# A two-layer graph network on one core: second-layer sums in a buffer of their own, another order of the gathers, a ring of 12 tiles, and empty slots not fetched

## What was changed

The second layer's sums get a buffer of their own (`agg`), so a second-layer unit waits for `y` of its columns `c` and for its own slots, no longer for `y` of its rows. `ys` is added to the sums once, ahead of the last eight second-layer units. The order of the units is planned in steps of one tile: seven steps of GpSimd's time per unit. The ring has 12 buffers in place of 16. The slots that hold no entry get the column number 16384, which the gathers' new bounds check leaves out; the gathered buffers are zeroed once at the start.

```diff
-RING = 16
+RING = 12
-LAG = 2
-START = 18
+START = 144
+BATCH = 7
...
-    second = sorted(((t, c, h) for t in range(4) for c in range(NCLS) for h in range(2)),
-                    key=lambda u: (max(u[0], u[1]), u[1] == 3, u))
...
+    whole = [(t, c, h) for t in range(4) for c in range(NCLS) for h in range(2)]
+    first, second, now = list(whole), list(whole), START
+    order, first_plan, second_plan, y_at = [], [], [], {}
+    columns_at = lambda t, c: 16 * (8 * t + 2 * c + 2) + 11
     while first or second:
+        ready = []
+        if first:
+            t, c, h = first[0]
+            at = max(now, columns_at(t, c))
+            if len(first_plan) >= 3:
+                at = max(at, first_plan[-3][3] + 10)
+            ready.append((at, 0, 0, first[0]))
+        for t, c, h in second:
+            if c in y_at:
+                at = max(now, columns_at(t, c), y_at[c])
+                if len(second_plan) >= 3:
+                    at = max(at, second_plan[-3][3] + 5)
+                ready.append((at, 1, c, (t, c, h)))
+        at, layer, _, unit = min(ready)
+        now = at + BATCH
+        plan = second_plan if layer else first_plan
+        k0 = 8 * max(-(-(now + 2) // 8), plan[-1][3] // 8 + 1 if plan else 0)
+        plan.append((*unit, k0))
+        order.append((layer + 1, *unit))
+        (second if layer else first).remove(unit)
+        if not layer and unit[1:] == (NCLS - 1, 1):
+            y_at[unit[0]] = k0 + 13 + 17
+    return order, first_plan, second_plan
...
+        agg = sb("second_sums", [P, NT, D])
-        agg = ring[:, RING // 2:RING // 2 + NT * D // SEC, :].rearrange("p a (t d) -> p (a t) d", d=D)
...
-                        V.tensor_scalar(columns[:, u * UNIT:(u + 1) * UNIT], slot_ps[:, 0:UNIT], base + 2 * SEC - 1,
-                                        None, ALU.min).then_inc(S["columns_ready"], 1)
-                        then(V.tensor_tensor(shared[:], biti[:, 0, :], biti[:, 1, :], ALU.min))
+                        V.tensor_tensor(shared[:], biti[:, 0, :], biti[:, 1, :], ALU.min)
+                        then(V.tensor_tensor(empty[:], biti[:, 0, :], biti[:, 1, :], ALU.max))
                         V.tensor_reduce(over[:, u:u + 1], shared[:], AX.X, ALU.max)
+                        then(V.tensor_scalar(empty[:], empty[:], 0.0, float(2 * N), ALU.is_equal, ALU.mult))
+                        V.scalar_tensor_tensor(out=columns[:, u * UNIT:(u + 1) * UNIT], in0=slot_ps[:, 0:UNIT],
+                                               scalar=base + 2 * SEC - 1, in1=empty[:], op0=ALU.min, op1=ALU.max)\
+                            .then_inc(S["columns_ready"], 1)
...
                         if b == LATE[0]:
                             set_flag()
                             then(V.memset(wide_a[:], 0.0))
+                            then(V.tensor_tensor(agg[:], agg[:], ys[:], ALU.add))
-                        rows = ys[:, 16 * t + CT * h:16 * t + CT * h + CT, :]
+                        rows = agg[:, 16 * t + CT * h:16 * t + CT * h + CT, :]
...
+                nc.gpsimd.memset(gat[:, 2], 0.0)
+                nc.gpsimd.memset(ygat[:], 0.0).then_inc(gather_cleared, 1)
...
                             nc.gpsimd.indirect_dma_start(gat[:, j % 3, u, :], None, table[:, :],
-                                                         bass.IndirectOffsetOnAxis(columns[:, at + u:at + u + 1], 0))\
+                                                         bass.IndirectOffsetOnAxis(columns[:, at + u:at + u + 1], 0),
+                                                         bounds_check=N - 1, oob_is_err=False)\
...
-                        known = ytable[0:16 * P * (max(t, c) + 1), :]
-                        pool.wait_ge(S["y_written"], 32 * (max(t, c) + 1))
+                        known = ytable[0:16 * P * (c + 1), :]
+                        pool.wait_ge(S["columns_ready"], t * NCLS + c + 1)
+                        pool.wait_ge(S["y_written"], 32 * (c + 1))
```

More of the change, by code:

```diff
@@ L82, in schedule @@
 def schedule():
-    first = [(t, c, h) for t in range(4) for c in range(NCLS) for h in range(2)]
-    second = sorted(((t, c, h) for t in range(4) for c in range(NCLS) for h in range(2)),
-                    key=lambda u: (max(u[0], u[1]), u[1] == 3, u))
-    y_at, order, slot = {}, [], START
+    whole = [(t, c, h) for t in range(4) for c in range(NCLS) for h in range(2)]
+    first, second, now = list(whole), list(whole), START
+    order, first_plan, second_plan, y_at = [], [], [], {}
+    columns_at = lambda t, c: 16 * (8 * t + 2 * c + 2) + 11
     while first or second:
[L93 to L106, removed]
+        ready = []
[21 more added lines that the diff above has]
+    return order, first_plan, second_plan
 def graph_layers(nc, x, adj, W0, b0, scale0, Wq, bq, scale_q, Wk, bk, scale_k, att_bias, att_scale,
@@ L118, in graph_layers @@
     assert NS == NC == 8 and D == 64 and ST == NCLS == 4
-    order = schedule()
-    first_plan = [(t, c, h, (s + LAG) * 8) for layer, t, c, h, s in order if layer == 1]
-    second_plan = [(t, c, h, (s + LAG) * 8) for layer, t, c, h, s in order if layer == 2]
+    order, first_plan, second_plan = schedule()
     NB = len(first_plan)
@@ L171, in graph_layers @@
         shared = sb("slot_of_both", [P, UNIT])
+        empty = sb("column_if_empty", [P, UNIT])
         over = sb("overflow", [P, UNITS])
@@ L251, in graph_layers @@
         S = {k: sem(k) for k in names}
+        gather_cleared = sem("gather_cleared")
         gathered = [sem(f"gathered_{i}") for i in range(3)]
@@ L853, in second_step @@
                             then(V.memset(wide_a[:], 0.0))
+                            then(V.tensor_tensor(agg[:], agg[:], ys[:], ALU.add))
                         dve.wait_ge(S["product_ready"], b + 1)
-                        rows = ys[:, 16 * t + CT * h:16 * t + CT * h + CT, :]
-                        V.tensor_tensor(rows, rows, product_ps.rearrange("p (t d) -> p t d", d=D), ALU.add)\
-                            .then_inc(S["product_added"], 1)
+                        rows = agg[:, 16 * t + CT * h:16 * t + CT * h + CT, :]
+                        product = product_ps.rearrange("p (t d) -> p t d", d=D)
+                        if all(u[0:3:2] != (t, h) for u in second_plan[:b]):
+                            V.tensor_copy(rows, product).then_inc(S["product_added"], 1)
+                        else:
+                            V.tensor_tensor(rows, rows, product, ALU.add).then_inc(S["product_added"], 1)
                         dve.wait_ge(S["product_added"], b + 1)
@@ L891, in _ @@
             def _(pool):
+                nc.gpsimd.memset(gat[:, 2], 0.0)
+                nc.gpsimd.memset(ygat[:], 0.0).then_inc(gather_cleared, 1)
+                pool.wait_ge(gather_cleared, 1)
                 pool.wait_ge(S["table_written"], 16 * NC)
                 j = b = 0
-                for layer, t, c, h, slot in order:
+                for layer, t, c, h in order:
                     at = (t * NCLS + c) * UNIT + h * CT
```

## The computation

```python
def _L0_gnn_ref(x, adj, W, b, scale, Wq, bq, scale_q, Wk, bk, scale_k, att_bias, att_scale):
    h = lorentz_linear(x, W, b, scale)
    q = lorentz_linear(h, Wq, bq, scale_q)
    k = lorentz_linear(h, Wk, bk, scale_k)
    qm = jnp.concatenate([-q[:, :1], q[:, 1:]], axis=-1)
    att = adj * jax.nn.sigmoid((2.0 + 2.0 * (qm @ k.T)) / att_scale + att_bias)
    support = att @ h
    inner = -support[:, :1] ** 2 + jnp.sum(support[:, 1:] ** 2, axis=-1, keepdims=True)
    return support / jnp.sqrt(jnp.clip(jnp.abs(-inner), 1e-08, None))

def _L1_gnn_ref(H, W, b, gamma, beta, A):
    A = A + I
    d = rsqrt(A.sum(axis=1))
    out = (d[:, None] * A * d[None, :]) @ (H @ W + b)
    out = (out - out.mean(axis=0)) * rsqrt(out.var(axis=0) + BN_EPS) * gamma + beta
    return leaky_relu(out, negative_slope=0.01)

h = jnp.maximum(_layernorm(x), 0.0)
x = x + _L0_gnn_ref(h, adj, ...)
h = jnp.maximum(_layernorm(x), 0.0)
x = x + _L1_gnn_ref(h, adj, ...)
```

## Where the time went without the edit

| | before |
|---|---|
| median time (3 runs) | 1193.56 us |
| the profiled execution: time, span | 1191.61 us, 1189.8 us |
| PE, DVE, ACT, POOL busy | 689.4, 740.0, 703.0, 539.7 us |
| DMA moved | 306.33 MB |
| of it, GpSimd's queue (q0) | 25.20 MB, 13.2% of 16 engines' span |
| mean granted TensorE clock | 0.721 |

### One profiled run, no edit

One profiled execution on the slowest core, in us unless ns is written; L12 is line 12 of the kernel. 1 busy time (PEld: TensorE's weight loads), 2 busy tenths in 40 slices (PEclk: granted clock), 3 DMA queues, 4 the chain that ended last, 5 costly groups with the idle time before them and its releaser, 6 DMA issues. The chain is left out here.

```text
span 1189.8 us, 23795 instructions
## 1 busy us (share of the span) xinstructions
PE 689.4 (58%) x8757; PEld 346.9 (29%) x8757; DVE 740.0 (62%) x1826; ACT 703.0 (59%) x1328; POOL 539.7 (45%) x523
## 2 busy tenths in 40 slices
PE   3666777774867687656765757577667362112120
PEld 1333333331323253322422322134233252111110
DVE  5697989785556867649674647696566260014338
ACT  4998988897767767665785758659667120010000
POOL 0000000007465536723267656252757777777733
PEclk9887777777778768866777768778878565555555
DMA  9999999999999999999999989999995222111103
GB/s 319 358 411 357 312 328 325 326 361 310 286 326 346 335 286 333 267 311 320 349 342 282 326 279 366 358 310 372 323 272 196 45 36 37 27 27 26 27 14 71
DMA packets 118813, 306.33 MB, mean 257 GB/s; under 512 B 34726, under 2 KB 44838, under 8 KB 118694
## 3 DMA queue, kind: packets, MB, share of 16 engines
q1 hardware_dynamic: 85670, 273.29, 62.9%
q0 software_dynamic: 16384, 25.20, 13.2%
q10 hardware_dynamic: 16640, 6.29, 2.0%
HBM read 296.33 MB, written 8.39 MB: 256 GB/s over the span
## 5 line engine op out<-in xcount | busy, mean ns | idle before, releaser
L587 ACT ACTIVATE adj_abs<-adj_ring 128x1024 bf16<-128x1024 f32 x512 | 535.2, 1049 | 78.5 <-DMA adj_ring<-in_adj 67.4
L680 PE MATMUL packed_ones<-adj_is_one,const_b_sb 128*128 128x512 bf16 x1024 | 369.0, 470 | 240.3 <-DVE adj_is_one L868 238.5
L902 POOL DMA_INDIRECT gathered<-key_and_h_table,slot_columns x256 | 272.4, 1064 | 487.2 <-DMA key_and_h_table<-gathered 265.3
L868 DVE TENSOR_SCALAR adj_is_one<-adj_ring 128x1024 bf16<-128x1024 f32 x512 | 346.5, 711 | 146.7 <-DMA adj_ring<-in_adj 101.5
L912 POOL DMA_INDIRECT gathered_y<-y_table,slot_columns x256 | 255.6, 998 | 127.7 <-issue 77.4
L680 PEld LDWEIGHTS packed_ones<-adj_is_one,const_b_sb 128*128 128x128 bf16 x1024 | 85.4, 108 | 426.1 <-DVE adj_is_one L868 385.9
L339 ACT ACTIVATE chunk_transposed<-side_work 64x512 f32<-64x512 f32 x64 | 37.6, 587 | 112.0 <-PE side_work L288 111.5
L856 DVE TENSOR_TENSOR y_rows<-y_rows,work 128x512 f32<-128x512 f32 x32 | 22.0, 686 | 128.1 <-PE work L393 128.1
L587 ACT ACTIVATION_READ_ACCUMULATOR adj_abs<-adj_ring 128x1 f32 x512 | 97.5, 190 | 0.0
L393 PE MATMUL work<-gathered_y,batch_mask 32*32 32x64 f32 x1536 | 40.5, 282 | 70.8 <-DMA gathered_y<-y_table,slot_columns 69.0
L1119 ACT ACTIVATE bn_vectors<-bn_vectors 128x64 f32<-128x64 f32 x1 | 0.3, 256 | 113.1 <-DVE bn_vectors L1145 113.1
(11 more groups left out here) (203 smaller groups left out, 881.3 us busy)
## 6 DMA issues: line engine op xcount, KB each, us to landing
adj_ring<-in_adj SPq DMA_DIRECT2D x512, 512.0 KB, 15.0
key_and_h_table<-gathered ACTq DMA_DIRECT2D x8, 512.0 KB, 8.7
gathered<-key_and_h_table,slot_columns POOLq DMA_INDIRECT x256
gathered_y<-y_table,slot_columns POOLq DMA_INDIRECT x256
y_table<-y_rows ACTq DMA_DIRECT2D x8, 256.0 KB, 12.0
out<-x_rows SPq DMA_DIRECT2D x8, 256.0 KB, 2.6
const_b_sb<-in_const_b SPq DMA_DIRECT2D x1, 350.0 KB
x_rows<-in_x SPq DMA_DIRECT2D x1, 256.0 KB, 6.7
```

The costliest lines, as they stand in the source:

```text
L587: act.activation(absb[:, k % 2, :], ring[:, k % RING, :], ACT.Abs, accum_out=rowsum[:, col:col + 1]).then_inc(row_summed, 1)
L680: ins = pe.matmul(key_ps[o][:, cols], cb[:, 120 - at:248 - at], eqb[:, k % EB, cols], start=False, stop=(i == 15))
L868: V.tensor_scalar(eqb[:, k % EB, :], ring[:, k % RING, :], 1.0, None, ALU.is_equal)\
L902: nc.gpsimd.indirect_dma_start(gat[:, j % 3, u, :], None, table[:, :], bass.IndirectOffsetOnAxis(columns[:, at + u:at + u + 1], 0))\
```

## Forecast, written ahead of the run

The stream of `adj`, then GpSimd, bound the kernel: last slot columns at 926.6 us plus 140 us of units gives 1067, plus 47 gives 1114 us span, 1116 us time; less 10 for skipping, 1106 us, range 1065 to 1150.

## On the chip

Faster: a run takes 9.5% less time than it did.

The changed kernel takes 1079.26 us (median of 4 runs, 1076.85 to 1081.6) against 1192.32 us for the kernel before (4 runs, 1188.96 to 1193.73): a ratio of 0.9055, with a 95% interval of 0.9021 to 0.9089, or 113 us less. Each ratio with an interval is taken over fast runs alone, so it needn't be the quotient of the two medians beside it.

The account below looks back on a forecast made before the run.

Parts of the forecast that it names:

- The order: Second-layer units run once y of their columns is there; seven more run in the stream, leaving 14 behind the last slot columns.
- the skipping: Leaving out about half of the fetched rows takes some 12 MB from the stream: slots 10 to 30 us earlier, 10 booked.
- The bounds: Stream of `adj` bounds up to about 912 us, then GpSimd, at 1.25 us an indirect DMA or 10 us a unit.
- The 47 us that the prediction put behind the last gather: From the last gather to the end of the span: 47 us, which the change hardly touches.
- 14 units of 10 us behind the last slot columns: After the last slot columns at 926.6 us, GpSimd runs 14 units, 140 us, to 1067 us.
- The bounds check, of unknown price: On GpSimd's gathers: no row shows what the check does to the 1.0 us of an indirect DMA.
- The feared way to a slower kernel: Check slows each of 512 indirect DMAs by half; GpSimd bounds everything, about 1230 us; chance of slower 0.06.

## Afterwards

### Why the prediction held, and which of its terms were wrong

The main cause of the measured outcome is that 32 thousand fetches, half of all, no longer read one and the same row of their table. In the kernel before, every empty slot named row 0; the changed kernel doesn't fetch for empty slots. With the kernel before changed in nothing but that (empty slots name 2048 different rows in turn, all are fetched) it went from 1190.97 to 1101.4 us, 90 us of the 113 us that the whole change measured. With the empty slots left out and nothing else changed it went from 1199.16 to 1117.56 us. The new order, the separate sums and the ring of 12 without the skipping gave 12 us (1199.16 to 1186.87 us). Once the fetches of row 0 are gone they give more, 38 us with spread rows (1101.4 to 1063.53 us).

The forecast was 1106 us, in a range of 1065 to 1150, and 1079.26 us were measured. The direction and the range held, the account didn't: two of its terms were mis-sized in opposite directions, and that the sum came out 27 us off is luck in part. The order was to give 77 us and gave 12 by itself, the skipping was to give 10 and gave 82 by itself.

- **The bounds, the stream of `adj` up to its last slot columns (the table that names the rows to fetch) and then GpSimd.** This held for the kernel before, where GpSimd's last wait ends at 886 us and the last slot columns come at 926.6 us. In the changed kernel it held in part: the last wait of GpSimd ends at 723 us, and from there 28 units follow one another for 305 us up to the last gather, so the last slot columns at 855.3 us hold nothing up. The 47 us that the prediction put behind the last gather were right: 46 to 48 us in every kernel.
- **The order shortens what GpSimd has left behind the last slot columns by seven units of 10 us, and the stream pays little for it.** This step failed. The rest did shrink from 215.8 to 146.0 us in the kernel with the order alone, against a forecast of 140. But its last slot columns came at 984.2 us instead of 926.6 us: the stream gave back 58 of the 70 us. The prediction looked for free time of GpSimd and found it, but had only a part of an estimated 10 to 30 us for what the moved units, and a ring of 12 tiles, take from the stream. The ring of 12 alone costs 13 us (1190.97 to 1203.86 us); the rest hangs on the moved units together with the fetches of row 0, and perhaps on the smaller ring beside them. Where the empty slots are spread over 2048 rows, the new order with its ring delays the last columns by 17 us only (833.6 to 850.9 us), and shortens the time from 1101.4 to 1063.53 us. These are runs beside different runs of the kernel before, but their ratios to it say the same (0.9229 and 0.8899).
- **Skipping takes 12 MB of small reads out of a saturated stream, an estimated 10 to 30 us, of which 10 were booked.** This is the other mis-sized term. The last slot columns came 71 us earlier in the changed kernel, and 86 us earlier with the skipping alone. The bytes were right (25.20 to 12.72 MB). But the estimate named only the bytes, not which row they came from, and the gathers cost the 16 DMA engines 157 us before, 84 us when the same bytes came from spread rows, and 49 us when they were skipped (4.6% of 1074.9 us). Of the 108 us that went, 73 belong to the repeated row and 35 to the bytes, an estimate from these three times as they stand: with every slot fetched from row 0 the figure itself was 146 us beside a ring of 12 alone (12.3% of 1190.8 us) and 170 us with the new order (14.4% of 1177.5 us). The tiles of `adj` aren't waited for any more: VectorE and ScalarE waited 101.5 and 67.4 us for tiles of `adj` before, and 3.8 and 0.4 us in the changed kernel.
- **14 units of 10 us behind the last slot columns, 140 us.** In the changed kernel it is 172.7 us. GpSimd starts 129 indirect DMAs in that stretch, 16 units, at 1.34 us each: now that the stream is faster, GpSimd is about two units behind when the last slot columns arrive (the last first-layer gather starts 41 us after them, against 20 us in the kernel with the order alone). Of 760 us from its first to its last gather it waits some 57 us, where it waited 200 of 877 before. These 143 us less, and some 27 us more for the gathers themselves and the gaps between them, are the 116 us by which that stretch became shorter.
- **The bounds check, of unknown price.** It costs 54 ns of each indirect DMA of the second layer (944 to 998 ns at the median with every slot fetched) and 32 ns of the first layer's (1017 to 1049 ns), 21 us of GpSimd's busy time over 512 of them. The feared way to a slower kernel, a check that makes every indirect DMA half again as long, did not come. Where GpSimd bounds the kernel it matters: with spread rows in place of the check the kernel takes 1063.53 us, 16 us less than the changed kernel (0.8899 of the kernel before against 0.9055), though it fetches twice the bytes. In the profiled executions 9 of 11 us of that lie behind GpSimd's last long wait, which ends at 721 and 723 us.

That the time of an indirect DMA in GpSimd's row didn't fall when half of its rows were left out fits the Trainium skill, page "Perfetto Trace Analysis", section "DMA Instruction — SWDGE (GPSIMD)": the end that the profiler reports for such a DMA is when the last descriptors have been generated, not when the data have been moved. The traces agree: with every slot fetched and no check the median is 944 ns both with one repeated row and with spread rows, while the DMA engines' time for it differs by 73 us.

What stays open: how the moved units and the fetches of row 0 together cost the stream 45 to 58 us. From 300 to 850 us, in the kernel with the new order and every slot fetched from row 0, the gathers took 18.8% of the DMA engines' time in place of 16.9%, but the tiles of `adj` lost 5.7 points, so most of the loss is idle time of the DMA engines that no run here isolates. ScalarE waited 126.3 us for tiles in it, 67.4 before. Nor was a ring of 16 tried beside the new order, since the buffer of the sums takes its place, so the smaller ring can't be ruled out as a part of it.

### What to carry to other kernels

Padding of a gather's list isn't free because its result is masked away, and here it was dearest when all of it named one index: give the padding different rows, which costs a few small vector operations, and compare that with leaving it out by a bounds check, by which engine is the bottleneck. Read a DMA queue's share of engine time and its bytes together: here, from 300 to 850 us, the gathers moved 163 GB/s of engine time beside the stream's 370, and 323 beside 389 once their rows were spread. Such a gap is a reason to look at the addresses. And when work is moved into a stretch that "has room" on its own engine, ask what it costs the stream that bounds that stretch: here it gave back 58 of 70 us.

### What the runs showed of the hardware that was not expected

- Indirect fetches of 512 and 256 bytes that all name one row of a table in HBM were slow, and they slowed down what ran beside them. The same 25.20 MB took 157 us of the 16 DMA engines' time when half came from row 0, and 84 us when that half was spread over 2048 rows; the median tile of `adj` landed 17.7 us after its issue in the one case and 9.2 us in the other. Whether it is the row itself or a larger piece of memory around it was not tried.
- With the repeated row gone, the core reached some 410 GB/s for long stretches in the middle of the stream; before, only three of 40 slices were above 370. GB/s in 40 slices of 300 to 850 us, first the kernel before:

```profile
GB/s 232 355 321 333 335 364 300 345 333 279 324 305 331 222 304 248 366 375 282 292 363 393 336 322 294 247 325 344 276 274 368 360 351 351 341 287 361 406 328 335
```

  and the kernel before with the rows of empty slots spread:

```profile
GB/s 357 413 410 410 409 412 353 202 250 307 401 401 346 412 408 282 299 344 403 363 407 410 411 410 409 410 409 410 411 335 302 323 408 367 411 409 411 184 30 39
```

- An indirect DMA of 128 rows of 256 bytes with a bounds check held GpSimd for 54 ns longer than one without, whether rows were left out (997 to 999 ns at the median) or not (998 ns).
